# A decoder layer on eight cores: two sets of self-attention stacks, a ring of three chunk pairs, loads on two queues, and a new order of all engines' work

## The chip, the cores and the metric

The kernel runs on one Trainium2 chip, the same program on each of 8 cores, every core with 4 of the 32 batch elements. No data passes between cores. The metric is the device time of the slowest core in microseconds. The median of three runs of the kernel before is 280.78 us (279.4 to 282.49). The granted clock of TensorE has two levels in the records, 1.2 and 2.4 GHz; the profile gives its mean as a share of the upper one.

## The reference

One layer, float32 throughout, model width 256, 16 heads of 16, feed-forward width 1024, 256 tokens per element and 77 of context:

```
xn = adaln(x, cond, ln1);  q, k, v = split(xn @ qkv_w.T);  q, k = rope(q), rope(k)
x  = x + softmax(q k^T / 4) v @ sa_out_w.T                      # A: self-attention
xn = adaln(x, cond, ln2);  q = rope(xn @ q_w.T)
k  = rope(ctx @ k_w.T);    v = ctx @ v_w.T
x  = x + softmax(q k^T / 4) v @ ca_out_w.T                      # B: cross-attention
xn = adaln(x, cond, ln3)
x  = x + gelu(xn @ ffn_w1.T + b1) @ ffn_w2.T + b2               # C: feed-forward
adaln(x) = (x - mean) / sqrt(var + 1e-5) * (1 + gamma) + beta;  gamma, beta = split(cond @ w.T + b)
```

## The kernel before, in words

**Split products.** Every product of TensorE takes operands rounded to the matmul's own 32-bit format. To keep float32 precision each operand is a rounded high part and a remainder (low part), and a product is three: high by high, low by high, high by low. A high part is made by a copy (on ScalarE or VectorE), a low part by a subtraction (on GpSimd, or on VectorE where the time is short). Weights are loaded into `stage`, and `w_lo` has the same place: the remainder overwrites what was loaded. This is done once for ten weights in the order `HIGHS`.

**Self-attention of one batch element (layer "A", batches 0 to 3).** `statistics`, `variance` (VectorE), `power` (GpSimd), `normalise` (ScalarE), a transpose on TensorE, `modulate` (ScalarE) with gamma and beta as columns, then `split_high` and `split_low`, and the products `project(bt, "q")`, `"k"` and `project_values`. `rotate` on VectorE applies the rotation, `rotated_high` and `rotated_low` split the result. SyncE then copies it within the on-chip memory into two stacks, `q_st_A` and `k_st_a`, in which each head pair has its row blocks (high, low and a block for maxima): 12 copies of 128 KB and one that clears rows, counted by `stacked["A"]`. TensorE multiplies the stacks (`scores_self`, 8 calls for 16 maxima), VectorE takes maxima (`maxima_self`), `negate` splits the negated maxima, `max_transpose` turns them, `max_copy` copies them, and `max_rows` on SyncE writes them as rows into `q_st_A`. The second product (`shifted_self`) then gives the scores less their maximum, transposed; `exps` on ScalarE writes 16 blocks into 8 slots of `probs`; `weighted` multiplies by the values with a column of ones; `outputs`, `output_natural`, `divide`, `output_transpose`, `output_high`, `output_low`, `output_product` and `residual` end the layer.

There is one `q_st_A` and one `k_st_a`: the stacks of batch k+1 can be written only after the last `shifted_self` of batch k. `rotate` of a batch also waits until the stacks of the batch before have landed, as it overwrites their source `rot_c`.

**Cross-attention ("B")** is the same with `q_st_B` (6 copies and one that clears) and context keys `k_st_b`, made once for all batches. **Feed-forward ("C")**: `hidden(bt, k)`, k from 0 to 3, gives two chunks of 128 hidden units; `gelu` (ScalarE) writes `h_f`, with two places, `gelu_high` (VectorE) and `gelu_low` (GpSimd, for batch 3 VectorE) write `h_hi` and `h_lo`, which hold all eight chunks of a batch. `feed_forward_out(bt, part)` has 16 parts, token half by token half, into one bank, and `residual(bt, "C")` adds it at the end.

**Order.** Each engine's sequence of calls is written out by hand at the end of its block; every engine works strictly in that order and waits for semaphores. PSUM banks and `probs` slots are assigned to each use and batch by the tables `BANKS` and `PROBS`. All loads, all stack copies and all stores are issued by SyncE and so stand in one queue. Lines that the prediction's steps touch: L360 (loads), L409 (`clear_rows`), L414 (stack copies), L466 (`max_rows`), L904 and L913 (maxima), L858 to L862 (`rotate`), L1061 (split products), L1161 and L1189 (self scores and shifted scores), L1225 (`weighted`), L1274 (second feed-forward product).

## Time and profile before

| | |
|---|---|
| median of the runs | 280.78 us |
| profiled execution | 282.36 us |
| span of its slowest core | 280.6 us |
| TensorE busy | 211.4 us (75%) |
| VectorE | 147.4 us (53%) |
| ScalarE | 130.7 us (47%) |
| GpSimd | 88.6 us (32%) |

The shares are means over the whole span. No engine is full, so the time is set by who waits for whom, and by TensorE's clock, which halves the speed of its work where it is low. Busy time of TensorE counts a slow matmul as longer, so a stretch can be "busy" at half speed; a stretch is to be read with its granted clock beside it.

### The profile page before, as it was taken

Reading aid. Unit: us, or ns where it says so; the run is one execution under the profiler, and the core shown is the slowest. Engines: PE = TensorE matmul, PEld = TensorE weight load, DVE = VectorE, ACT = ScalarE, POOL = GpSimd, SP = SyncE. Lnnn points to the kernel's source line nnn. Section 1 sums busy time; section 2 is a strip of 40 time slices with the busy share of each in tenths; the row PEclk is TensorE's granted clock in tenths of the full one; section 3 lists DMA queues with packets and bytes.
Section 4 is the critical chain, followed back from the end, with each engine's and each line's share of the span. In section 5 each row is a group of like instructions: output and inputs, shape, how many; then the busy total and the mean of one; then the engine's idle time right before and its main releaser. Section 6 shows DMA issues by size and latency. Waiting matters only on the chain.

```text
span 280.6 us, 4694 instructions; the slowest of 8 cores (271.2 to 280.6 us)
## 1 busy us (share of the span) xinstructions
PE 211.4 (75%) x1693; PEld 169.3 (60%) x1693; DVE 147.4 (53%) x346; ACT 130.7 (47%) x249; POOL 88.6 (32%) x90
## 2 busy tenths in 40 slices
PE   7379301839857695991777989899797897897995
PEld 2279101537556583561645859787474897786995
DVE  7269030965218972333894627996266358124160
ACT  2334363037820137431462596665749741784140
POOL 8984158131301330000311134521005364117400
PEclk9759755558986888555775799999999798999799
DMA  6945898100440004043000065002300012100011
GB/s 143 286 165 119 235 291 193 31 5 2 111 123 0 0 7 110 2 134 102 2 5 5 18 187 142 7 5 65 91 8 6 2 52 60 44 0 2 0 40 37
DMA packets 16390, 19.91 MB, mean 71 GB/s; under 512 B 1920, under 2 KB 14416, under 8 KB 16080
## 3 DMA queue, kind: packets, MB, share of 16 engines
q1 hardware_dynamic: 16368, 19.61, 25.1%
q8 instruction: 14, 0.23, 0.4%
q14 instruction: 8, 0.07, 0.1%
HBM read 7.57 MB, written 1.05 MB: 31 GB/s over the span
## 4 chain that ended last, share of the span: by engine, by line
PE 46%; DVE 12%; issue 12%; SPq 10%; DMA 9%; POOL 5%; ACT 5%; DVEq 0%; ACTq 0%; POOLq 0%
PE bank L1061 20%; SPq L414 8%; PE bank L1274 6%; PE bank L1225 5%; DMA stage<-in_w 5%; PE bank L1189 3%; PE bank L1176 2%; PE bank L1234 2%; DVE mx_A L904 2%; DMA q_st_B<-rot_c_c 2%; PE bank L1106 2%; PE bank L1043 2%; PE bank L1161 2%; DVE xr L956 2%; ACT probs L695 2%
## 5 line engine op out<-in xcount | busy, mean ns | idle before, releaser
L695 ACT ACTIVATE probs<-bank 128x512 f32<-128x512 f32 (+1 forms) x96 | 49.3, 614 | 13.9 <-PE bank L1189 11.2
L904 DVE TENSOR_REDUCE mx_A<-bank 128x2 f32<-128x512 f32 x64 | 39.6, 681 | 13.9 <-PE bank L1161 13.9
L1161 PE MATMUL bank<-k_st_a,q_st_A 64*128 64x256 f32 x128 | 17.4, 383 | 20.5 <-DMA q_st_A<-rot_c_q 12.8
L1161 PEld LDWEIGHTS bank<-k_st_a,q_st_A 64*128 64x128 f32 x128 | 12.2, 242 | 26.3 <-DMA q_st_A<-rot_c_q 13.2
L913 DVE TENSOR_REDUCE mx_B<-bank 128x4 f32<-128x308 f32 x32 | 13.7, 474 | 24.9 <-PE bank L1176 24.9
L1225 PE MATMUL bank<-probs,v_a 128*32 128x256 f32 x256 | 19.7, 431 | 2.6 <-ACT probs L695 2.6
L580 POOL TENSOR_TENSOR h_lo<-h_f,h_hi 128x512 fp32r<-128x512 f32 x12 | 15.5, 1297 | 18.2 <-DVE h_hi L967 18.2
L533 POOL TENSOR_TENSOR w_lo<-stage,w_hi 128x512 fp32r<-128x512 f32 (+1 forms) x8 | 16.7, 2086 | 13.0 <-ACT w_hi L616 13.0
L721 ACT ACTIVATE h_f<-bank,small_t 128x256 f32<-128x256 f32 x32 | 13.3, 470 | 16.0 <-PE bank L1061 15.2
L1274 PE MATMUL bank<-w_hi,h_hi 128*128 128x256 f32 x64 | 20.3, 318 | 0.0
L1061 PE MATMUL bank<-t_hi_C,w_hi 128*128 128x256 f32 x64 | 19.2, 300 | 0.5 <-POOL t_lo_C L558 0.5
L1274 PE MATMUL bank<-w_lo,h_hi 128*128 128x256 f32 x64 | 19.4, 304 | 0.0
L1274 PE MATMUL bank<-w_hi,h_lo 128*128 128x256 f32 x64 | 19.4, 303 | 0.0
L1061 PE MATMUL bank<-t_hi_C,w_lo 128*128 128x256 f32 x64 | 18.5, 289 | 0.0
L1061 PE MATMUL bank<-t_lo_C,w_hi 128*128 128x256 f32 x64 | 18.4, 288 | 0.0
L564 POOL TENSOR_TENSOR rot_c_q<-rot_c_q,rot_h_q 128x512 fp32r<-128x512 f32 x3 | 3.8, 1282 | 43.6 <-ACT rot_h_q L679 43.6
L1061 PE MATMUL bank<-w_hi,o_hi 128*128 128x256 f32 x32 | 11.1, 346 | 8.3 <-DVE o_lo L947 8.3
L616 ACT ACTIVATE w_hi<-stage 128x512 fp32r<-128x512 f32 (+1 forms) x10 | 8.7, 881 | 17.1 <-DMA stage<-in_wca 7.2
L956 DVE TENSOR_TENSOR xr<-bank,xr 128x512 f32<-128x512 f32 x12 | 8.3, 689 | 15.8 <-PE bank L1274 11.1
L1189 PE MATMUL bank<-q_st_A,k_st_a 64*128 64x256 f32 x128 | 15.0, 350 | 1.9 <-ACT probs L695 1.5
L646 ACT ACTIVATE t_f<-bank,gb 128x256 f32<-128x256 f32 x24 | 12.2, 561 | 8.3 <-PE bank L1106 5.7
L1189 PEld LDWEIGHTS bank<-q_st_A,k_st_a 64*128 64x128 f32 x128 | 10.6, 217 | 7.6 <-ACT probs L695 3.7
(163 smaller groups left out, 561.9 us busy)
## 6 DMA issues: line engine op xcount, KB each, us to landing
k_st_a<-rot_h_k SPq DMA_DIRECT2D x16, 128.0 KB
stage<-in_w SPq DMA_DIRECT2D x2, 1024.0 KB, 12.1
q_st_A<-rot_h_q SPq DMA_DIRECT2D x16, 128.0 KB
q_st_B<-rot_h_c SPq DMA_DIRECT2D x16, 128.0 KB
lnw_s<-in_lnw SPq DMA_DIRECT2D x3, 512.0 KB, 8.4
xr<-in_x SPq DMA_DIRECT2D x4, 256.0 KB, 8.6
k_st_a<-rot_c_k SPq DMA_DIRECT2D x8, 128.0 KB
q_st_A<-rot_c_q SPq DMA_DIRECT2D x8, 128.0 KB
```

Source lines behind the costliest of these rows:

```text
L414: sp.dma_start(dst[slot:P:BLK, :, :].bitcast(f32), src).then_inc(signal, 16)
L533: g.tensor_tensor(w_lo[:, columns(name)], stage[:, columns(name)], w_hi[:, columns(name)].bitcast(f32), ALU.subtract).then_inc(w_lo_ready[ ...
L580: g.tensor_tensor(h_lo[:, 2 * k:2 * k + 2, :], h_f[:, k % 2, :].rearrange("p (c n) -> p c n", c=2), h_hi[:, 2 * k:2 * k + 2, :].bitcast(f3 ...
L695: s_.activation(probs[0:rows, PROBS[f"{s}{k}"][bt], :], bank(f"{s}shift{k}", bt)[0:rows, :], ACT.Exp, scale=SCALE).then_inc(p_done[s].sem, 1)
L904: v.reduce_max(mx["A"][:, t, par, pair:pair + 2], bank(f"Ascore{k}", bt).rearrange("p (a n) -> p a n", a=2), AX.X).then_inc(mx_done["A"].s ...
L913: v.reduce_max(mx["B"][:, t, :, 2 * c:2 * c + 2].rearrange("p q a -> p a q"), bank(f"Bscore{k}", bt)[:, 0:4 * LCP].rearrange("p (a q n) -> ...
L956: v.tensor_tensor(acc, bank("Fout" if s == "C" else s + "out", bt), acc, ALU.add).then_inc(res_done[s].sem, 1)
L1061: last = mm(out_, l, r, start=(k == 0), stop=(k == n - 1))
L1161: last = mm(o[par][:, j * L:(j + 1) * L], q_st["A"][r, 2 * c + j, t * P:(t + 1) * P], k_st_a[r, 2 * c + j, :], start=True, stop=True)
L1189: last = mm(o[par][:, t * L:(t + 1) * L], k_st_a[r, pair, t * P:(t + 1) * P], q_st["A"][r, pair, :], start=True, stop=True)
L1225: last = mm(o[VW * j:VW * (j + 1), :], l, r, start=(t == 0), stop=(s == "B" or t == NT - 1))
L1274: last = mm(o[:, t * D:(t + 1) * D], h_[:, f, t * P:(t + 1) * P], w__[:, f, :], start=(f == 0 and n == 0), stop=(f == NF - 1 and n == 2))
```

## The change

1. `q_st` and `k_st` for layer A come in two sets; batch bt uses set bt % 2, and its copies wait for the shifted scores of batch bt - 2. Clearing rows has a semaphore of its own (`cleared`), so `stacked["A"]` counts 12.
2. `h_f` and `h_lo` share one place, as do `t_f` and `t_lo` of each layer: remainders are written over what they are the remainder of. `h_f`/`h_lo` and `h_hi` are a ring of 3 chunk pairs instead of 2 places and a whole batch. `gelu` waits until the product of the pair three before has been made; `modulate` waits until the products of the batch before have used `t_f`.
3. `feed_forward_out(bt, k)` takes both token halves of a pair, into two banks; the last residual and the stores are in halves.
4. Ten loads are issued by ScalarE at its start, eleven by SyncE.
5. Normalisation of 0A, 0B, 0C and 3C is on VectorE, from one `xn` for all layers; the two small steps of `variance` take constants as second tensors.
6. `probs` has 6 slots. The rows of ones are copied by one copy of 4 rows a stack. Clears of the stacks are on GpSimd in another order; `q_st_B` lies where context buffers were and is cleared after they are used.
7. All orders, `BANKS` and `PROBS` are new. Batches 0 to 3 of self-attention come closer together, and batch k+1 is scored among the shifted scores of batch k; the first feed-forward block starts after the scores of the last self-attention and of cross-attention 2.

```diff
-NSLOT = 8
+NSLOT = 6
+NRING = 3
...
+        def overlaid(name, low_name, shape):
+
+            with nc.sbuf_tensor(name, shape, f32) as full:
+                pass
+            return full, sb(low_name, shape, f32r)
...
+        h_f, h_lo = overlaid("h_f", "h_lo", [P, NRING, 2, L])
+        h_hi = sb("h_hi", [P, NRING, 2, L], f32r)
...
+        def ring(bt, k):
+            return (NF // 2 * bt + k) % NRING
...
             def stack_keys_high(bt):
                 sp.wait_ge(*rhi_done["k"].at(bt))
-                if bt == 0:
-                    sp.wait_ge(zeroed["kA"], 1)
+                if bt < 2:
+                    sp.wait_ge(zeroed[f"kA{bt}"], 1)
                 else:
-                    sp.wait_ge(*shifted["A"].at(bt - 1))
+                    sp.wait_ge(*shifted["A"].at(bt - 2))
...
+            load_input(0); load_small(); load_weight("q"); load_weight("k"); load_weight("v"); load_input(1)
+            load_context(); load_weight("ck"); load_weight("cv"); load_weight("sa"); load_weight("cq")
+            clear_rows(0, "A"); ones_rows(0); clear_rows(1, "A"); ones_rows(1); ones_rows(2)
+            stack_queries_high(0, "A", "q"); stack_queries_low(0, "A", "q"); stack_keys_high(0); stack_keys_low(0)
+            stack_context_keys(0); stack_context_keys(1); stack_queries_high(1, "A", "q")
+            stack_queries_low(1, "A", "q"); max_rows(0, "A"); stack_keys_high(1); stack_keys_low(1)
+            clear_rows(0, "B"); clear_rows(2, "A"); max_rows(1, "A"); stack_queries_high(2, "A", "q")
+            stack_keys_high(2); stack_queries_low(2, "A", "q"); stack_keys_low(2); clear_rows(3, "A")
+            stack_queries_high(0, "B", "c"); max_rows(2, "A"); stack_queries_low(0, "B", "c")
...
+            stack_queries_low(3, "B", "c"); store(0, 0); store(0, 1); max_rows(3, "B"); store(1, 0); store(1, 1)
...
+            def zero_cross_queries():
+                pool.wait_ge(*v_ready["B"].at(B - 1))
+                pool.wait_ge(kx_proj, 2)
+                pool.wait_ge(ctx_lo, 1)
+                g.memset(q_st["B"][:].bitcast(f32), 0.0).then_inc(zeroed["qB"], 1)
...
             def gelu(bt, k):
                 act.wait_ge(*f1.at(bt, k + 1))
...
+                before = NF // 2 * bt + k - NRING
+                if before >= 0:
+                    bt_, k_ = before // (NF // 2), before % (NF // 2)
+                    act.wait_ge(*(proj_out["C"].at(bt_) if k_ == NF // 2 - 1 else f2.at(bt_, k_ + 1)))
...
+            load_norm_weight(0); load_rope(); load_norm_weight(1); load_norm_weight(2); load_input(2)
+            load_weight("ca"); load_weight("w1"); load_bias(); load_weight("w2"); load_input(3)
...
+                v.tensor_tensor(nmean[s][:], mv[s][:, :, 0], minus_one[:], ALU.mult)
+                v.tensor_tensor(ve[s][:], mv[s][:, :, 1], eps_t[:], ALU.add).then_inc(var_done[s].sem, 1)
...
+            def normalise(bt, s):
+                dve.wait_ge(*nmr_done[s].at(bt))
+                if XN_USE[s][bt]:
+                    dve.wait_ge(*ln_t[XN_USE[s][bt][0]].at(XN_USE[s][bt][1]))
+                for t in range(NT):
+                    v.tensor_scalar(xn[:, t, :], xr[:, bt, t, :], mv[s][:, t, 0:1], rstd[s][:, t:t + 1],
+                                    ALU.subtract, ALU.mult).then_inc(xn_done[s].sem, 1)
...
+            def feed_forward_out(bt, k):
+                o = [fill(f"Fout{t}", bt) if k == 0 else bank(f"Fout{t}", bt) for t in range(NT)]
+                pe.wait_ge(*hlo_done.at(bt, k + 1))
+                weights("w2", bt)
+                (wh, wl), r = w_["w2"], ring(bt, k)
+                for t in range(NT):
+                    for j in range(2):
+                        ts = slice(t * P, (t + 1) * P)
+                        hh, hl = h_hi[:, r, j, ts], h_lo[:, r, j, ts]
...
+            weighted(0, "A", 0); shifted_self(0, 4); scores_self(1, 0); weighted(0, "A", 1); scores_self(1, 1)
+            shifted_self(0, 5); norm_transpose(3, "A"); scores_self(1, 2); shifted_self(0, 6); weighted(0, "A", 2)
...
+            output_natural(3, "B", 1); hidden(2, 2); output_transpose(3, "B"); hidden(2, 3); output_product(3, "B")
+            feed_forward_out(1, 3); feed_forward_out(2, 0); feed_forward_out(2, 1); norm_transpose(3, "C")
+            feed_forward_out(2, 2); feed_forward_out(2, 3)
```

## Rows read from the trace of the kernel before

**Rows 1.** Cores: span from first to last instruction, mean granted clock.

```profile
core 4: 280.6 us, clock 0.811
```

**Rows 2.** Stretches of core 4: busy time and instructions of each engine, granted clock, DMA.

```profile
core 4: us, PE busy (x) PEld busy (x) DVE busy (x) ACT busy (x) POOL busy (x), PEclk, DMA share, GB/s
...
28.20:47.90 19.70, 2.31 (x22) 1.31 (x20) 2.35 (x8) 8.67 (x14) 10.19 (x6) 0.59 0.91 244
47.90:157.00 109.10, 81.01 (x577) 59.92 (x577) 63.79 (x139) 39.64 (x77) 19.29 (x18) 0.69 0.16 43
101.30:137.00 35.70, 25.56 (x165) 17.37 (x163) 14.76 (x32) 14.01 (x26) 4.10 (x4) 0.62 0.25 70
157.00:277.30 120.30, 108.15 (x984) 93.03 (x982) 62.74 (x161) 71.90 (x140) 37.69 (x37) 0.95 0.15 42
```

**Rows 3.** TensorE's waits: releaser, total us, times, longest.

```profile
PE bank L1161 <- DMA q_st_A<-rot_c_q: 12.8, 1, 12.8
PE bank L1061 <- DVE o_lo L947: 8.3, 3, 5.9
```

**Rows 4.** SyncE's issues: start, duration, copy, count.

```profile
34.09 1.29 SPq L414 DMA_DIRECT2D q_st_A<-rot_c_q  x2
```

**Rows 5.** The chain that ended last, in order: start, duration, step.

```profile
30.14 13.72 DMA stage<-in_w
...
81.35 2.41 DMA k_st_a<-rot_c_k
...
265.55 5.76 PE bank L1061 x48
271.31 5.98 PE bank L1274 x48
277.32 0.69 DVE xr L956
```

**Rows 6.** Main-memory traffic of the span, from the page.

```profile
HBM read 7.57 MB, written 1.05 MB: 31 GB/s over the span
```

**Rows 7.** VectorE's instructions in order: start, duration, line, shapes, idle before.

```profile
48.74 9.66 DVE L904 TENSOR_REDUCE mx_A<-bank 128x2 f32<-128x512 f32 x16 [11.34 <-PE bank L1161]
...
63.72 0.69 DVE L858 TENSOR_TENSOR rot_c_q<-bank,rope_t 128x512 f32<-128x512 f32 x1 [2.93 <-PE bank L1061]
...
65.38 0.42 DVE L862 TENSOR_TENSOR rot_c_q<-rot_c_q,rot_s 128x256 f32<-128x256 f32 x1
...
76.91 0.26 DVE L936 RECIPROCAL rden<-bank 128x16 f32<-128x16 f32 x1 [1.05 <-PE bank L1234]
...
77.82 0.42 DVE L938 TENSOR_TENSOR o_n<-bank,rden 128x256 f32<-128x256 f32 x1
...
91.84 0.74 DVE L825 BATCH_NORM_STATS2 stats_B<-xr 128x6 f32<-128x256 f32 x2
...
92.98 0.16 DVE L837 TENSOR_SCALAR ve_B<-mv_B 128x2 f32<-128x2 f32 x1
...
234.64 3.18 DVE L913 TENSOR_REDUCE mx_B<-bank 128x4 f32<-128x308 f32 x8 [0.73 <-PE bank L1176]
```

**Rows 8.** TensorE's steps at the upper clock level.

```profile
139.80 0.74 PE L1161 MATMUL bank<-k_st_a,q_st_A 64*128 64x256 f32 x8
...
160.11 1.07 PE L1225 MATMUL bank<-probs,v_a 128*32 128x256 f32 x16
...
168.87 1.05 PE L1234 MATMUL bank<-ident,o_st 128*128 128x128 f32 x8
```

**Rows 9.** Gelu of pair 0 of batch 3 and its remainder on VectorE.

```profile
267.03 0.84 ACT L721 ACTIVATE h_f<-bank,small_t 128x256 f32<-128x256 f32 x2 [5.43 <-PE bank L1061]
...
268.36 0.69 DVE L975 TENSOR_TENSOR h_lo<-h_f,h_hi 128x512 fp32r<-128x512 f32 x1
```

**Rows 10.** A small VectorE operation and the GpSimd clear beside it.

```profile
5.16 1.85 DVE L837 TENSOR_SCALAR ve_A<-mv_A 128x2 f32<-128x2 f32 x1
5.16 1.82 POOL L515 MEMSET k_st_a<- 1x2048 f32 x1
```

More of the change, by code:

```diff
@@ L491, in _ @@
+            sp.wait_ge(*out_stored.at(B - 1))
         @block.gpsimd
@@ L978, in _ @@
[L978 to L981 removed]
+                r = ring(bt, k)
+                v.tensor_tensor(h_lo[:, r], h_f[:, r], h_hi[:, r].bitcast(f32), ALU.subtract)\
+                    .then_inc(hlo_done.sem, 1)
@@ L1007, in _ @@
-            maxima_self(3, 3); residual(2, "A"); statistics(2, "B"); maxima_self(3, 4); gelu_high(0, 3)
-            variance(2, "B")
-            for k in range(5, 12):
+            divide(0, "A", 0); split_high(2, "A"); divide(0, "A", 1); maxima_self(1, 14); maxima_self(1, 15)
+            negate(1, "A"); output_low(0, "A"); rotate(2, "q"); rotate(2, "k"); residual(0, "A")
+            statistics(0, "B"); variance(0, "B"); normalise(0, "B"); split_high(0, "B")
+            for k in range(4):
+                maxima_self(2, k)
@@ new lines, in _ @@
+            rotate(0, "c")
+            for k in range(4, 14):
+                maxima_self(2, k)
+            split_high(3, "A"); maxima_self(2, 14); maxima_self(2, 15); negate(2, "A"); rotated_low(0, "c")
+            divide(1, "A", 0); divide(1, "A", 1); rotate(3, "q"); rotate(3, "k")
+            for k in range(4):
+                maxima_cross(0, k)
+            output_low(1, "A")
+            for k in range(4, 8):
+                maxima_cross(0, k)
+            negate(0, "B"); residual(1, "A"); statistics(1, "B"); variance(1, "B")
@@ L1028, in _ @@
-            gelu_high(3, 3); gelu_low(3, 3); residual(3, "C")
+                maxima_cross(1, k)
+            negate(1, "B"); split_high(2, "B"); divide(0, "B", 1); output_low(0, "B"); rotate(2, "c")
+            residual(0, "B"); statistics(0, "C"); variance(0, "C"); normalise(0, "C"); maxima_cross(2, 0)
+            maxima_cross(2, 1); maxima_cross(2, 2); split_high(0, "C")
+            for k in range(3, 7):
+                maxima_cross(2, k)
+            divide(3, "A", 0); divide(3, "A", 1); maxima_cross(2, 7); negate(2, "B"); divide(1, "B", 0)
```

808 lines of the change are left out of this document (379 added, 429 removed), and 3 rows, old and new, of the table XN_USE.

## The prediction

> **What bounds the kernel now.** I read the views in the order in which they narrow the question: the clock and span of the cores, busy time by stretch, TensorE's waits, SyncE's issues around the longest wait, the chain of waits, and then single steps for prices. The slowest core spans 280.6 us [rows 1]; the profiled execution took 282.36 us, so 1.8 us lie around the span, and it is 1.6 us above the median of 280.78. My sum is made against this execution.
>
> The stretches show two kernels in one [rows 2]. From 157 us on TensorE is busy 108.15 of 120.3 us at a granted clock of 0.95, near its upper level of 2.4 GHz. Before that it is not: 2.31 us busy out of 19.7 between 28.2 and 47.9, then 81.01 of 109.1 at a mean clock of 0.69, with a stretch (101.3 to 137) at 0.62, not far from the lower level of 1.2 GHz. VectorE is busy 63.79 of the 109.1 us, ScalarE 39.64: nobody is full. The attention part is a serial chain that starves all engines.
>
> The waits say of what [rows 3]: the largest is 12.8 us for the stacked queries of batch 0; the second, 8.3 us, is the output product behind `o_lo`, which stands on VectorE behind `rotate` of the next batch, which waits for the stacks of the batch before. SyncE's issues explain the first: the last two copies of the query stack are issued from 34.09 to 35.38 [rows 4], and the scores start at 47.9, 12.5 us later. In the chain of waits the same kind of copy takes 2.41 us when nothing is queued ahead, and a one-megabyte weight load issued just before the stack takes 13.72 [rows 5]. So the stack stood behind loads. The same chain ends with the two halves of the last feed-forward block, 5.76 and 5.98 us.
>
> **The change, stage 1: until batch 0 is scored (47.9 now).** Ten loads go to ScalarE's queue, so that behind SyncE's own loads only the stacks stand. The loads read 7.57 MB [rows 6]; counted from the code, SyncE's queue keeps 2.6 MB and adds 12 stack copies of 128 KB (1.57 MB) before scoring. The rate of the full stretch is 244 GB/s at a DMA share of 0.91 [rows 2], 260 for a share near 1. If the two queues share evenly, SyncE's 4.2 MB are through when 8.4 MB are: 32 us, after some 3 us until data flows: 35 us. Bounds: without fair sharing all 9.2 MB go first, at 244 GB/s and 3 us, 41; with free engines issue sets it (q and k are rotated by about 24, as now; the last six copies at 1.29/2 us each [rows 4], plus 2.41): 30. I take 35, since the loads on both queues are of one kind. SyncE first waits for GpSimd to clear the second key stack; nothing stands behind it but the stacks themselves, and the rotated queries come later than that clear.
>
> The row behind that choice is the 12.5 us of the stack queued behind loads of its own queue. The Trainium skill, "DMA: Bandwidth & Descriptors", section "Issuing engines are not separate DMA queues", speaks against the change: issuing from several engines only saves issue time, since all run on the same 16 DMA engines. By that alone stage 1 would end at the 41 us of the upper bound.
>
> ScalarE now issues ten DMAs ahead of its first arithmetic: at 1.29/2 each [rows 4] some 6 us, hidden until the first norm product, which needs its half megabyte of weights anyway; now it needs them too. If its queue should fill, ScalarE is held some 5 us longer; that stays inside the bound of 41.
>
> **Stage 2: from there to the first feed-forward product.** With two sets of stacks, batch k+1 may be stacked and scored while batch k is shifted; the new order scores all four A batches first, with cross-attention 0 to 2 between. VectorE carries most here. Its list in the new order, priced by [rows 7]: 64 self maxima at 9.66/16, 38.6 us; 9 rotations (three batches of q and k, c of 0 to 2) of 2.1 us from 63.72 to 65.80, 18.9; 24 cross maxima at 3.18/8, 9.5; five pairs of divisions at 1.33 (76.91 to 78.24), 6.7; five statistics with variance at 1.3 (91.84 to 93.14), 6.5; eight residuals and `o_lo` at 0.61, 4.9; splits, negations, one low part and two of the moved normalisations, 6.7. Sum 92 us. TensorE's work beside it is 90 us at full clock (below), so neither is much over the other.
>
> What does not go: one batch's dependence from negated maxima through transpose, copy and row DMA (2.4), to shift, and the keys of the next batch. SyncE works in order. `max_rows(0,"A")` stands before `stack_keys_high(1)`, so batch 1 is scored after 9.7 of maxima, 2.5 of negation and `rotate(1,"k")`, 1.3 of rounding and 3.9 + 2.4 of issues and landing, 20 us after batch 0 and not 10: VectorE, with work of its own in it, idles 5 us. Batch 2's keys wait for `rotate(2,"k")` after maxima 1: 5 more; batch 3 and the cross stacks (`stack_queries_high(0,"B")` stands ahead of `max_rows(2,"A")`, TensorE and ScalarE wait for both) 8. 18 us together. GpSimd's new wait in `zero_cross_queries` has `rotated_low(1,"k")` behind it, but the values it waits for are copied when the maxima end, a little before `rotate(1,"k")` is done.
>
> The clock: 90 us of work would take 130 at the 0.69 of the same part now, and 95 at 0.95. I take the middle, 0.82, or 110 us. VectorE's 92 + 18 covers that only if the two interleave perfectly; I add 8 us. Stage 2: 118 us, until 153.
>
> **Stage 3: the rest.** TensorE's work at full clock, from single steps [rows 5, 8]: 516 instructions of projections and first feed-forward products at 5.76/48 (0.12 us), 192 second feed-forward ones at 5.98/48, 384 weighted at 1.07/16, 320 of 64 rows at 0.74/8, 64 cross scores and some 150 transposes at 1.05/8. Less 60 products already done by 35 us: 55 + 24 + 26 + 30 + 28, about 162 us. After 153 stand four FFN blocks (4 x 11.74 = 47) and of attention cross 3, half of 2, ends of 1 and A3, 25: 72. That leaves the 90 above. The last 120 us of now give 0.90 busy times 0.95 clock, 0.85: 72/0.85 = 85, until 238. The ring of three pairs makes gelu of a pair wait for the product of three pairs earlier. In the end run, pair 3's gelu starts after `feed_forward_out(3,0)`; the gelus, the cast and the subtraction take 2.02 us (267.03 to 269.05) [rows 9], the two products before its use 2 x 5.98/4, 3.0: hidden, with 1 us to spare; without that cover it would cost the 2 us once. Six probability slots instead of eight are hidden too, since an exponential waits for the weighted product 6 exponentials (3.6 us) back. From the last matmul to the end 3.3 us [rows 5]; halved residual and stores save 0.3.
>
> **Small edits.** Four normalisations go from ScalarE to VectorE, which I price as the statistics on the same tiles, 0.74 a pair [rows 7]. The two small variance operations become two-tensor operations on constants: `ve_A` took 1.85 us beside a GpSimd memset and ended with it, where `ve_B` took 0.16 [rows 10, 7]. Together they are worth between 0 and 2 us early on, less than the span between my bounds of stage 1, and I count nothing. The ones and zeros by fewer, wider copies and the eight half stores change SyncE's count by a few issues of 0.64 us, ahead of nothing late: `max_rows(3,"B")` stands behind two stores of batch 0, which is finished first.
>
> The 1.85 us fit the Trainium skill, "SBUF — State Buffer", section "Who interferes with whom": VectorE's two-port modes and GpSimd hold one port pair exclusively. The rule turns against the new normalisations, which are of that kind; each could wait for one GpSimd step, and if all four did so with a weight split the gain of these edits would be gone.
>
> **Sum:** 35 + 118 + 85 + 3 = 241 us of core span, + 1.8 = 243. For waits of single microseconds that the new order brings on the slowest of eight cores, and which I have not listed, I add 2: 245.
>
> **Rivals.**
> (a) TensorE goes dense at once: idle gaps end, the clock stays up. Then 162 us of work at 0.90 from 35 on: 215, + 5 = 220. For it: the clock of 0.95 after 157. Against: VectorE's 92 us and the in-order SyncE. Chance 0.10.
> (b) The clock in attention is that of the worst stretch now (0.62 [rows 2]): 90/0.62 = 145 instead of 118, 272 us. For it: the same light products of 64 rows; against: fewer gaps. Chance 0.14.
> (c) Loads don't share and ScalarE is held: +6 to +11, 251 to 256. Chance 0.10.
> (d) Slower than before. The place is the attention stage with all feed-forward work moved behind it: no dense work is left there to hold the clock. At the lower level throughout, 90 us become 180, 62 more than 118, or 307. It decides from 37 us of loss, when stage 2 takes 155: each us of work at the lower level costs one more, so 65 of the 90 must run there. Against: [rows 2] has 0.69 even with the idle gaps. Chance 0.05.
> (e) The second set of stacks brings nothing since the chain of keys is as late as ever: gain from stage 1 alone, 270. Chance 0.06; the wait of 8.3 us for `o_lo` would stay.
> The forecast case, 232 to 256, has 0.55.
>
> **Numbers.** Predicted 245. The range of 230 to 274 takes in (c), (e) and (b) and leaves out (a), (d) and the ends of (b) and of the forecast: some 0.2. What a measurement can tell from no change is about 1%. Faster by over 1%: 0.91; within 1%: 0.03; slower: 0.06.
>
> **What would show it.** First `Ascore` at 30 to 41 us instead of 47.91 (stage 1). Batch 1 scored some 20 us later, and the wait of TensorE for `o_lo` below 3 us (stage 2). First `h_f` near 155 us. Clock of the stretch 50 to 150 at 0.75 or more. The last 85 us at 90% busy. If the gain is small, I expect the clock of attention below 0.7; if first scores are at 41, sharing failed. The forecast is wrong in kind if VectorE is neither busy nor next to full in 50 to 150 us.

## The result, and the profile after

The changed kernel takes **248.07 us** (median of 4 runs, 246.0 to 248.84) beside 280.78 us of the kernel before on the same chip, a ratio of 0.882 with a 95% interval of 0.873 to 0.891. The prediction was 245, 230 to 274. In some executions the cores of one die (0 to 3 or 4 to 7) show a lower granted clock and take over 1% longer, or the whole run lies over 1.5% above the fastest of its kernel: every run time here is the median of the other executions. The profiled execution took 248.84 us, the span of its slowest core (2) is 246.8; beside [rows 1] the cores lie between 239.0 and 246.8.

The total is near, its parts are not. First the stretches of the changed kernel, core 2 (columns as in [rows 2]: length, then busy time and instructions of TensorE, its weight loads, VectorE, ScalarE, GpSimd, then granted clock, DMA share, GB/s), then two steps of TensorE (start, duration, step) and the first feed-forward product of the kernel before, and two steps of the chain of waits:

```profile
0.00:42.70 42.70, 22.48 (x127) 16.08 (x127) 24.31 (x50) 14.59 (x26) 24.37 (x40) 0.72 0.83 225
42.70:174.00 131.30, 110.26 (x966) 81.42 (x967) 98.04 (x210) 72.02 (x140) 36.19 (x30) 0.83 0.22 63
174.00:244.20 70.20, 68.54 (x604) 63.44 (x602) 38.09 (x99) 40.10 (x78) 28.12 (x27) 1.00 0.08 25
```
```profile
42.68 0.99 PE L1218 MATMUL bank<-k_st_A,q_st_A 64*128 64x256 f32 x12 [0.99 <-DMA k_st_A<-rot_c_k]
172.27 0.36 PE L1117 MATMUL bank<-t_hi_C,w_hi 128*128 128x256 f32 x1
```
```profile
169.68 0.36 PE L1061 MATMUL bank<-t_hi_C,w_hi 128*128 128x256 f32 x1
```
```profile
6.19 20.95 DMA stage<-in_wck
...
238.47 5.77 PE bank L1332 x48
```

Batch 0 is scored at 42.68 (before 47.91), the first feed-forward product starts at 172.27, the last ends at 244.24. The three stages are therefore 42.7, 129.6 and 72.0 us; the prediction had 35, 118 and 85. Two stages were longer than said, by 7.7 and 11.6, one shorter by 13.0. In the kernel before, the same three stages are 47.9, 121.8 and 107.6 us [rows 5]: stage 1 is 5 us shorter now, stage 2 is 8 us longer with more of the attention in it, and the gain shows as 36 us in stage 3, which is left with less. In the stretch of 131.30 us TensorE is busy 84% of the time where [rows 2] had 74%, and VectorE 98.04 us; the last 70 us are 98% busy at the full granted clock.

TensorE's waits (releaser, total us, times, longest), against [rows 3]:

```profile
PE bank L1162 <- DVE xn L888: 11.3, 3, 10.2
PE bank L1117 <- DVE mx_A L951: 4.5, 1, 4.5
PE bank L1152 <- ACT gb_t L670: 4.0, 2, 3.6
PE bank L1202 <- DVE nm_A L971: 3.3, 2, 1.8
PE bank L1246 <- DMA q_st_A<-m_rows_t: 2.8, 1, 2.8
PE bank L1233 <- DMA q_st_B<-rot_c_c: 2.6, 3, 1.8
PE bank L1218 <- DMA k_st_A<-rot_c_k: 2.6, 3, 1.2
```

The 12.8 us for the stack and the 8.3 for `o_lo` are gone. What is new are two waits behind VectorE. VectorE's own rows (start, duration, step, idle before) and GpSimd's beside them show what kind they are:

```profile
10.12 6.91 DVE L888 TENSOR_SCALAR xn<-xr,mv_A,rstd_A 128x256 f32<-128x256 f32 x2 [0.66 <-POOL nmr_A L603]
44.04 4.08 DVE L908 TENSOR_TENSOR rot_c_q<-rot_c_q,rot_s 128x256 f32<-128x256 f32 x1
48.05 0.41 DVE L909 TENSOR_TENSOR rot_c_q<-rot_c_q,rot_s 128x256 f32<-128x256 f32 x1
48.38 7.48 DVE L951 TENSOR_REDUCE mx_A<-bank 128x2 f32<-128x512 f32 x12
```
```profile
10.02 4.37 POOL L558 MEMSET k_st_b<- 128x1248 f32 x4
14.33 0.12 POOL L573 MEMSET v_a<- 128x32 f32 x1
14.39 0.15 POOL L574 MEMSET v_b<- 77x64 f32 x1
14.48 0.17 POOL L576 MEMSET v_a<- 128x16 f32 x2
14.57 0.26 POOL L578 MEMSET v_b<- 77x16 f32 x4
14.76 1.80 POOL L554 MEMSET k_st_A<- 128x2048 f32 x1
42.10 5.74 POOL L583 TENSOR_TENSOR w_lo<-stage,w_hi 128x512 fp32r<-128x512 f32 x2
```

The moved normalisation of batch 0, two instructions, takes 6.91 us and ends 0.5 us after GpSimd's 13 clears are through (16.56). One half of a rotation takes 4.08 us, the other half, of the same shape, 0.41; the long one ends 0.3 us after GpSimd's low part of `w1` (the second of the two instructions in the last line, of 128x2048, 4.50 us from 43.3). So batch 0 was scored early and its maxima begin no earlier than before (48.38, [rows 7] has 48.74).

The third new thing is in the loads: from issue to landing (name, queue, count, size, median us) they are slower than in the kernel before, where `wck` took 8.9 us. `wck` stands in the chain of waits with 20.95 us: ScalarE rounds in order and waits for it.

```profile
stage<-in_wq SPq DMA_DIRECT2D x1, 256.0 KB, 9.8
stage<-in_wck SPq DMA_DIRECT2D x1, 256.0 KB, 21.0
stage<-in_wcq SPq DMA_DIRECT2D x1, 256.0 KB, 27.1
stage<-in_w ACTq DMA_DIRECT2D x2, 1024.0 KB, 21.6
```

### The profile page after: what moved, and what is told of

The parts are those of the page before. It is cut to its first block, busy times and chain, and to the rows that moved or that the text cites. A ratio compares the mean times of both kernels' runs of the same rounds, so it can differ in the third digit from the quotient of the medians.

```text
span 246.8 us, 4713 instructions; the slowest of 8 cores (239.0 to 246.8 us)
## 1 busy us (share of the span) xinstructions
PE 201.3 (82%) x1693; PEld 160.9 (65%) x1693; DVE 160.9 (65%) x359; ACT 126.7 (51%) x241; POOL 88.7 (36%) x96
## 4 chain that ended last, share of the span: by engine, by line
PE 45%; DMA 18%; SPq 15%; DVE 13%; issue 3%; ACT 3%; POOL 1%; DVEq 0%; ACTq 0%
PE bank L1117 18%; SPq L452 13%; DMA stage<-in_wck 8%; PE bank L1282 6%; DMA k_st_A<-rot_c_k 6%; PE bank L1332 5%; DVE mx_A L951 5%; PE bank L1218 3%; PE bank L1233 3%; DMA q_st_B<-rot_c_c 3%; SPq L380 2%; PE bank L1259 2%; PE bank L1291 2%; DVE rot_c_q L908 2%; PE bank L1162 2%
## 5 line engine op out<-in xcount | busy, mean ns | idle before, releaser
L951 DVE TENSOR_REDUCE mx_A<-bank 128x2 f32<-128x512 f32 x64 | 39.8, 680 | 12.5 <-PE bank L1218 12.3
L1246 PE MATMUL bank<-q_st_A,k_st_A 64*128 64x256 f32 x128 | 16.5, 368 | 4.2 <-DMA q_st_A<-m_rows_t 2.8
L1218 PE MATMUL bank<-k_st_A,q_st_A 64*128 64x256 f32 x128 | 15.6, 342 | 4.5 <-DMA k_st_A<-rot_c_k 2.6
L1332 PE MATMUL bank<-w_hi,h_hi 128*128 128x256 f32 x64 | 18.6, 290 | 0.0
L1162 PE MATMUL bank<-ident,xn 128*128 128x128 f32 x48 | 9.4, 328 | 11.3 <-DVE xn L888 11.3
L1246 PEld LDWEIGHTS bank<-q_st_A,k_st_A 64*128 64x128 f32 x128 | 11.6, 234 | 10.7 <-issue 5.4
L1218 PEld LDWEIGHTS bank<-k_st_A,q_st_A 64*128 64x128 f32 x128 | 10.5, 208 | 10.9 <-issue 4.7
L1019 DVE CAST h_hi<-h_f 128x512 fp32r<-128x512 f32 x16 | 8.2, 510 | 13.3 <-ACT h_f L767 13.3
L1162 PEld LDWEIGHTS bank<-ident,xn 128*128 128x128 f32 x48 | 6.4, 167 | 14.0 <-issue 11.8
L1117 PE MATMUL bank<-t_hi_A,w_hi 128*128 128x256 f32 x32 | 11.8, 370 | 3.6 <-DVE t_lo_A L899 2.6
L608 POOL TENSOR_TENSOR t_lo_A<-t_f_A,t_hi_A 128x512 fp32r<-128x512 f32 x3 | 3.8, 1265 | 28.9 <-DVE t_hi_A L894 28.9
```

The costliest lines, as they stand in the source:

```text
L951: v.reduce_max(mx["A"][:, t, par, pair:pair + 2], bank(f"Ascore{k}", bt).rearrange("p (a n) -> p a n", a=2), AX.X).then_inc(mx_done["A"].s ...
L1117: last = mm(out_, l, r, start=(k == 0), stop=(k == n - 1))
L1162: last = tr(o[:, c * L + t * P:c * L + (t + 1) * P], xn[:, t, c * P:(c + 1) * P], ident[:])
L1218: last = mm(o[par][:, j * L:(j + 1) * L], q_st[f"A{bt % 2}"][r, 2 * c + j, t * P:(t + 1) * P], k_st[bt % 2][r, 2 * c + j, :], start=True, ...
L1246: last = mm(o[par][:, t * L:(t + 1) * L], k_st[bt % 2][r, pair, t * P:(t + 1) * P], q_st[f"A{bt % 2}"][r, pair, :], start=True, stop=True)
L1332: last = mm(o[t][:, 0:D], h_, w__[:, 2 * k + j, :], start=(k == 0 and j == 0 and n == 0), stop=(k == NF // 2 - 1 and j == 1 and n == 2))
```

## The experiments

Twelve kernels, each timed beside the kernel before. Time is that of the slowest of eight cores. Since the cores of one run differ by 2 to 10 us in span, the table also has the span of the middle core (median of the eight, then of the runs). Starts are those of the profiled slowest core; two of e8 are left out, and of e9 only the length of one maximum is used. In the changed kernel the scores of batch 0 start at 40.2 to 42.7 on its eight cores, so smaller differences in that column say nothing.

| kernel | us | ratio to before, 95% | middle core | batch 0 scored | maxima 0 begin | first feed-forward product |
|---|---|---|---|---|---|---|
| changed | 248.07 | 0.882 (0.873 to 0.891) | 241.8 | 42.7 | 48.4 | 172.3 |
| e1_port_gap | 247.13 | 0.875 (0.869 to 0.882) | 242.1 | 39.9 | 48.0 | 172.0 |
| e2_one_queue | 241.85 | 0.856 (0.851 to 0.860) | 236.9 | 41.3 | 43.4 | 165.2 |
| e3_scores_after | 264.27 | 0.938 (0.931 to 0.944) | 259.2 | 40.8 | 47.6 | 190.0 |
| e4_single_set | 289.64 | 1.026 (1.021 to 1.031) | 285.0 | 40.2 | 47.0 | 212.0 |
| e5_late_loads | 245.06 | 0.871 (0.850 to 0.891) | 240.1 | 48.0 | 50.1 | 168.5 |
| e6_split_low | 242.72 | 0.861 (0.842 to 0.880) | 238.7 | 40.3 | 43.7 | 166.9 |
| e7_one_queue_big_behind | 241.70 | 0.857 (0.831 to 0.884) | 235.4 | 33.2 | 35.2 | 165.2 |
| e8_before_two_queues | 275.83 | 0.982 (0.959 to 1.006) | 271.6 | | 44.2 | |
| e9_half_maxima | 243.97 | 0.869 (0.856 to 0.881) | 239.9 | | | |
| e10_queue_port_split | 242.29 | 0.862 (0.852 to 0.871) | 237.4 | 41.3 | 43.4 | 163.7 |
| e11_high_parts_later | 249.84 | 0.892 (0.884 to 0.901) | 243.3 | 31.8 | 33.8 | 169.8 |
| e12_loads_behind_row | 236.84 | 0.843 (0.836 to 0.849) | 233.3 | 31.2 | 33.5 | 158.7 |

From the start of the first feed-forward product to the end of the last, the changed kernel and each of its variants in this column takes 71.8 to 72.0 us, so what separates them arises before that product.

### Where the gain comes from: e3 and e4

e3 keeps both sets of stacks but scores batch k+1 only behind the shifted and weighted products of batch k; e4 takes the second set away as well (all `bt % 2` of set A become 0, copies wait for the shifted scores of batch bt - 1, and each row of maxima is issued ahead of the next batch's copies).

```diff
-            weighted(0, "A", 0); shifted_self(0, 4); scores_self(1, 0); weighted(0, "A", 1); scores_self(1, 1)
...
+            weighted(0, "A", 0); shifted_self(0, 4); weighted(0, "A", 1)
...
+            for k in range(7):
+                scores_self(1, k)
...
```

> The changed kernel with both sets of stacks, but TensorE scores batch k+1 only after all shifted scores and weighted products of batch k. Theory 1 (the gain is the interleaving of score and shift, which needs both sets): each of three batch steps loses some 5 to 8 us, 262 to 272 us. Theory 2 (the gain is in the early stacks alone, the copies off the path): 248 to 254 us.

> As e3_scores_after, and with one set of self-attention stacks: copies of batch k+1 wait for the last shifted scores of batch k, as in the kernel before. All else is the changed kernel. Theory 1: three times the issue of 12 copies and a landing, 7.7 + 2.4 us, less what hides, comes on the path on top of e3: 15 to 25 us more than e3, 278 to 292 us in all, near the kernel before. Theory 2 (orders of the feed-forward part and the ring carry the gain): 255 to 265 us.

Measured 264.27 and 289.64, theory 1 in both. The order is worth 16 us, the second set another 25: with one set the changed kernel is slower than the kernel before, by 2.6%. In e4 TensorE's largest wait is the one that the second set removes:

```profile
PE bank L1218 <- DMA k_st_A<-rot_c_k: 22.9, 3, 7.8
PE bank L1282 <- ACT probs L740: 8.0, 9, 1.9
PE bank L1218 <- DVE mx_A L951: 6.9, 7, 1.6
```

It is 22.9 us beside 2.6. e3 has no such wait, and starts the maxima of batch 1 at 77.06 where the changed kernel does at 69.82. So the two sets of stacks and the order that uses them carry the gain. What the ring, the moved normalisations and the halved last steps are worth by themselves was not tried; e4 has them all, and is not faster than the kernel before.

### The early normalisation: e1

GpSimd waits for the normalisation of batch 0 before it clears the context keys.

```diff
             def zero_context_keys(k):
+                if k == 0:
+                    pool.wait_ge(*xn_done["A"].at(0))
```

> The changed kernel, with one wait added on GpSimd: it starts to clear the context keys only after VectorE has normalised batch 0. Theory 1 (the port pair): in the changed kernel the two normalising instructions took 6.91 us beside back-to-back clears and the first transpose came at 17.2 us; here they take 1 us or less, the transpose comes at about 11 to 12, and the first self scores come 3 to 5 us earlier than 42.7; the run takes 243 to 246 us instead of 248. Theory 2 (startup is set by the loads): the normalisation is short but the first scores stay at 42 to 43, as the stack copies land when the loads are through; 247 to 249 us. Rival 3: no effect on the 6.91 us, so it was not the clears.

Measured 247.13, and the middle core did not move (242.1, 241.8): neither the 243 to 246 of theory 1 nor quite theory 2, as the scores start at 39.9, within what the cores of the changed kernel differ by. The step itself is repaired:

```profile
8.66 0.73 DVE L890 TENSOR_SCALAR xn<-xr,mv_A,rstd_A 128x256 f32<-128x256 f32 x2 [1.01 <-POOL nmr_A L605]
```

0.73 us in place of 6.91, TensorE's first transpose at 9.54 instead of 17.17. But `wck` still takes 21.1 us to land the stack copies are issued from 28.8 (29.3 before the repair), and one half of the rotation still takes 4.71 us beside `w_lo`, so the maxima begin at 48.0. The long step cost VectorE 6.2 us and nothing of it was on the path.

### The loads: e2, e5, e8

e2 issues all 21 loads on SyncE, in order of need, all ahead of the stacks.

```diff
-            load_input(0); load_small(); load_weight("q"); load_weight("k"); load_weight("v"); load_input(1)
-            load_context(); load_weight("ck"); load_weight("cv"); load_weight("sa"); load_weight("cq")
+            load_input(0); load_small(); load_norm_weight(0); load_weight("q"); load_weight("k"); load_rope()
+            load_weight("v"); load_input(1); load_context(); load_weight("ck"); load_norm_weight(1)
+            load_weight("cv"); load_weight("sa"); load_weight("cq"); load_norm_weight(2); load_input(2)
+            load_weight("ca"); load_weight("w1"); load_bias(); load_weight("w2"); load_input(3)
...
```

> The changed kernel with all 21 loads on SyncE's queue, those of ScalarE merged by need and all ahead of the stack copies. Theory 1 (queues share the 16 DMA engines): the last stack copy of batch 0 lands behind all 7.57 MB, near 41 to 44 us, little later than now (42.6), and the early loads land sooner, so the time is 246 to 250. Theory 2 (the second queue lets the stacks past the loads): first self scores at 48 or later, 253 to 256 us.

Measured 241.85, 6 us better than two queues and below what either theory allowed. The loads, and then GpSimd's low part of `w1` and the half of the rotation that had stalled:

```profile
stage<-in_wq SPq DMA_DIRECT2D x1, 256.0 KB, 6.6
stage<-in_wck SPq DMA_DIRECT2D x1, 256.0 KB, 9.2
stage<-in_w SPq DMA_DIRECT2D x2, 1024.0 KB, 17.4
```
```profile
35.32 4.50 POOL L585 TENSOR_TENSOR w_lo<-stage,w_hi 128x2048 fp32r<-128x2048 f32 x1
42.70 0.42 DVE L908 TENSOR_TENSOR rot_c_q<-rot_c_q,rot_s 128x256 f32<-128x256 f32 x1
```

`wq` 6.6 against 9.8, `wck` 9.2 against 21.0: with two queues, loads of which most are not needed for 50 us or more share the DMA engines with those that are waited for. The stacks, which the second queue was to free, come no later in one queue (41.34 against 42.68): their copies are issued from 23.0 instead of 29.3 us, but behind all loads. The 6 us come mainly from something that neither theory looked for. `w1` is rounded earlier, GpSimd has its low part done at 39.8, before the rotation begins at 41.4, and on every core both halves take 0.42 or 0.43 us; the maxima of batch 0 begin at 43.4 instead of 48.4. e6 and e10 below show how much of the 6 us that is.

e5 keeps two queues, but ScalarE issues seven of its ten loads behind its first arithmetic.

```diff
-            load_norm_weight(0); load_rope(); load_norm_weight(1); load_norm_weight(2); load_input(2)
-            load_weight("ca"); load_weight("w1"); load_bias(); load_weight("w2"); load_input(3)
-            norm_product_copy(0); weight_high("q"); modulate(0, "A"); weight_high("k"); weight_high("v")
+            load_norm_weight(0); load_rope(); load_norm_weight(1)
+            norm_product_copy(0); weight_high("q"); modulate(0, "A"); load_norm_weight(2); load_input(2)
+            weight_high("k"); weight_high("v"); load_weight("ca"); load_weight("w1")
...
+            modulate(1, "A"); rotated_high(0, "k"); load_bias(); load_weight("w2"); load_input(3)
...
```

> Still two queues, but ScalarE issues only the norm weights of layers 0 and 1 and the rope table at its start; its other seven loads come behind its first arithmetic. Theory 1, sharing of the 16 engines by loads that are needed later is what costs: weight ck lands in 9 to 12 us instead of 21, stage 1 and the whole go as with all loads in one queue by order of need, 241 to 243 us. Theory 2, two queues in themselves (more descriptors in turn, an order that mixes) are slower than one: no more than 1 us below the changed kernel, 247 to 249. If w1 and w2 then come too late for ScalarE, which waits for them in its order, the first exponentials are late and the time is above 249.

Measured 245.06, 3 us below the changed kernel with intervals that overlap, where theory 1 had 241 to 243. `wck` lands after 11.3 us, as theory 1 says, but the loads now run into the stack copies, and TensorE waits for those:

```profile
48.02 2.26 PE L1219 MATMUL bank<-k_st_A,q_st_A 64*128 64x256 f32 x16 [8.50 <-DMA k_st_A<-rot_c_k]
```

Batch 0 is scored at 48.0. The step that was to show which theory holds was confirmed, the time was not: holding loads back moved the collision instead of ending it.

e8 gives the kernel before its loads on two queues, with SyncE's eleven in the order of the changed kernel, and nothing else. The loads that stood between the key stack and the query stack of batch 0 are thereby gone from SyncE's queue.

```diff
-            weight_high("q"); weight_high("k"); normalise(0, "A"); norm_product_copy(0)
+            for dst, src, signal in (...):
+                act.dma_start(dst, src).then_inc(signal, 16)
+            weight_high("q"); weight_high("k"); normalise(0, "A"); norm_product_copy(0)
```

> The kernel before, with nothing changed but that the same ten loads go to ScalarE's queue ahead of its first arithmetic. Theory 1, what the old kernel lacked was a queue free for the stacks: the wait of 12.8 us for the query stack falls to 5 to 8 us, batch 0 is scored at 41 to 43, and the time falls by 4 to 6 us, to 275 to 278. Theory 2, sharing delays the early loads by as much as it frees the stacks: scores stay at 46 to 49, time 280 to 284.

Measured 275.83, ratio 0.982 with an interval that ends at 1.006, so the time is not clear of noise; the maxima of batch 0 begin at 44.17 instead of 48.74, and the middle core gains 4.8 us, which points to theory 1. The key stack is issued later than before (32.87 instead of 21.88), the query stack no longer stands behind megabyte loads. Whether moving those loads behind it in one queue would do more in the old kernel was not tried.

### The low parts in pieces: e6

```diff
-                g.tensor_tensor(w_lo[:, columns(name)], stage[:, columns(name)], ...)
+                whole = columns(name)
+                for a in range(whole.start, whole.stop, 512):
+                    part = slice(a, a + 512)
+                    last = g.tensor_tensor(w_lo[:, part], stage[:, part], ...)
...
```

> Changed kernel, but GpSimd makes the low parts of the weights w1 and w2 in pieces of 512 columns instead of 2048. Theory 1, VectorE stands behind a whole GpSimd instruction when it loses the port pair: the 4.08 us addition in the rotation of q of batch 1 falls to 1.5 or less, maxima of batch 0 begin some 3 us earlier, and the time falls by 2 to 3 us, to 245 to 246. Theory 2, VectorE stands until a whole row of back-to-back GpSimd instructions is through: the addition still takes about 4 us and the time stays at 247.5 to 249.

Measured 242.72, below the 245 to 246 of theory 1. The stalled half of the rotation, and the first maximum:

```profile
41.98 0.42 DVE L911 TENSOR_TENSOR rot_c_q<-rot_c_q,rot_s 128x256 f32<-128x256 f32 x1
42.32 1.49 DVE L912 TENSOR_TENSOR rot_c_q<-rot_c_q,rot_s 128x256 f32<-128x256 f32 x1
43.73 0.68 DVE L954 TENSOR_REDUCE mx_A<-bank 128x2 f32<-128x512 f32 x1
```

One piece takes GpSimd 1.3 us, and VectorE now stands for one piece (1.49, and 1.48 or 1.49 on each of the eight cores) and not for one whole low part (4.08). The middle core gains 3.1 us, about what theory 1 gave; of the slowest core's 5.3 the rest is no more than what cores of one run differ by (below).

### Is VectorE's list the limit of stage 2? e9

Each self maximum reads half a row of scores and takes 0.42 instead of 0.68 us; the number subtracted is then not the true maximum.

```diff
-                             bank(f"Ascore{k}", bt).rearrange("p (a n) -> p a n", a=2), AX.X)
+                             bank(f"Ascore{k}", bt).rearrange("p (a n) -> p a n", a=2)[:, :, 0:L // 2], AX.X)
```

> Changed kernel, but each of the 64 self-attention maxima of VectorE reads only the first half of each row of scores (so the subtracted number is not the true maximum). That takes about 0.3 us from each, some 20 us from VectorE, all of it in the stretch from first scores to the first feed-forward product; TensorE's work is unchanged. Theory 1, VectorE's list sets that stretch (the forecast's 92 + 18): 12 to 20 us faster, 228 to 236. Theory 2, TensorE sets it (110 us busy of 131 in that stretch) and VectorE only where a batch's chain begins, at most some 2 to 3 us for each of batches 0 and 1: 2 to 6 us faster, 242 to 246.

Measured 243.97, the middle core 1.9 us better. The edit takes 64 x 0.26, 17 us and not 20 from VectorE, and 2 to 4 of them come back. Theory 1's 12 to 20 us are ruled out: VectorE's list doesn't set the stage. That it counts where a batch's chain begins fits theory 2's numbers and e6; e9 alone doesn't show the place.

### Putting the pieces together: e7, e10, e11, e12

e7 is e2 with `ca`, `w1`, `b2`, `w2` and the input of batch 3 behind the stack copies of batch 0.

```diff
             stack_queries_high(0, "A", "q"); stack_queries_low(0, "A", "q"); stack_keys_high(0); stack_keys_low(0)
+            load_weight("ca"); load_weight("w1"); load_bias(); load_weight("w2"); load_input(3)
```

> All loads on SyncE by order of need as in the one-queue run, but ca, w1, b2, w2 and the input of batch 3 stand behind the stack copies of batch 0, as in the kernel before. Theory 1, stage 1 ends when the stack copies land and these are delayed by loads ahead: the first scores come at 37 to 38.5 us instead of 41.3 and the time is 238 to 240. Theory 2, the stack copies wait for rotations and for the issue of twelve copies (the last at 34.5 us), and ScalarE then stands for w1 and w2 in its order: first scores at 37 to 39 but the first exponentials later, time 242 to 246.

Measured 241.70, as e2; the middle core is 1.5 us better. Scores of batch 0 come at 33.2, earlier than either theory had them, and the first feed-forward product at 165.22 against 165.20 in e2: eight microseconds won at the start, none of them left there. ScalarE (start, duration, step, idle before) shows who took them:

```profile
34.27 0.63 ACT L665 ACTIVATE w_hi<-stage 128x512 fp32r<-128x512 f32 x1 [7.73 <-DMA stage<-in_wca]
39.11 1.91 ACT L665 ACTIVATE w_hi<-stage 128x2048 fp32r<-128x2048 f32 x1 [3.60 <-DMA stage<-in_w]
```

It works in order, and the roundings of `ca` and `w1` stand ahead of the context keys, the cross values and the rounded queries of batch 1. Theory 2 had the right mechanism.

e10 is e2, e1 and e6 in one.

> Three repairs in one: all loads on SyncE in order of need, GpSimd waits for the first normalisation ahead of its clears of the context keys, and the low parts of w1 and w2 in pieces of 512 columns. Theory 1, the gains of one queue (6 us) and of the pieces (5 us) are separate: 236 to 238. Theory 2, both ended at the same thing, maxima of batch 0 at 43.4 and 43.7 instead of 48.4 (in the one-queue run the 4 us stall was absent already): 241 to 242.5, and the early gap of GpSimd alone adds at most 1.

Measured 242.29, the middle core at 237.4: no better than e2 alone, as theory 2 had it. The gains of one queue and of the pieces are for the most part one gain, seen twice: both let the maxima of batch 0 begin near 43.5. Beside e6, which has the pieces and two queues, one queue brings 0.4 us by the slowest core and 1.3 by the middle one. So the slow landing of the early loads cost little by itself in this kernel; the stalled rotation cost most of the 6 us.

e11 is e10 with the loads of e7, and the roundings of `ca`, `w1` and `w2` moved among and behind the exponentials of batch 0; GpSimd makes their low parts later too.

```diff
-            weight_high("cv"); norm_product_copy(2); weight_high("ca"); context_keys_high(); weight_high("w1")
-            normalise(2, "A"); values_cross(0); rotated_high(1, "q"); weight_high("w2"); values_cross(1)
+            weight_high("cv"); norm_product_copy(2); context_keys_high()
+            normalise(2, "A"); values_cross(0); rotated_high(1, "q"); values_cross(1)
...
+            normalise(3, "A"); outputs(0, "A", 0); weight_high("ca")
...
```

> As the three repairs together, but ca, w1, b2, w2 and the input of batch 3 are issued behind the stack copies of batch 0, ScalarE rounds ca, w1 and w2 only between the exponentials and after the outputs of batch 0, and GpSimd makes their low parts after it has those of the rotated keys of batch 2. In the run with the big loads behind, maxima of batch 0 began at 35.2 us but ScalarE stood 7.7 and 3.6 us for these weights with the context keys and values behind it. Theory 1, that wait cost what the early scores had gained: now maxima 0 begin at 35 to 36, those of batch 1 at 58 to 60 instead of 63 to 65, and the time is 235 to 238. Theory 2, the chain after batch 0 (projection of the keys of batch 1, its rotation, its stack) is what counts and it is as late as before: 241 to 244.

Measured 249.84, worse than the changed kernel and outside both theories. What held the chain is a thing that neither had. Scores at 31.8, maxima done at 43.7; then:

```profile
29.86 0.59 SPq L380 DMA_DIRECT2D stage<-in_wca  x1
30.50 0.45 SPq L380 DMA_DIRECT2D stage<-in_w  x1
46.73 0.60 SPq L505 DMA_DIRECT2D q_st_A<-m_rows_t  x1
```
```profile
57.08 2.37 PE L1253 MATMUL bank<-q_st_A,k_st_A 64*128 64x256 f32 x16 [11.86 <-DMA q_st_A<-m_rows_t]
```

The 32 KB row of maxima, issued at 46.73, keeps the shifted product waiting until 57.08. In its queue are ahead of it 2.6 MB of loads, twelve copies of context keys and the query stack of batch 1. An early copy had put a later, smaller one in its own shadow.

e12 differs from e11 in the place of those loads: behind the row of maxima of batch 0 and the key stack of batch 1; `ca`, `w1` and `w2` are rounded still later, GpSimd's low parts of them stand one split further back, and x of batch 3 comes with the early loads.

```diff
             stack_queries_low(1, "A", "q"); max_rows(0, "A"); stack_keys_high(1); stack_keys_low(1)
+            load_weight("ca"); load_weight("w1"); load_bias(); load_weight("w2")
...
```

> As the run with the high parts later, with one difference in kind: ca, w1, b2 and w2 are issued not ahead of the row of maxima of batch 0 but behind it and behind the key stack of batch 1 (the input of batch 3 comes with the early loads), and are rounded behind that (w1 and w2 after ten exponentials of batch 1). In the run with the high parts later the row copy was issued at 46.7 us behind 2.6 MB of such loads and TensorE stood 11.9 us for it. Theory 1, that queue was the whole fault: the wait for the row falls to about 3 us, first maxima at 34 to 36, first cast of the feed-forward ring (h_hi) at 160 to 165 instead of 173.6, time 232 to 239. Theory 2, what is won early is given back where batch 1 begins (its keys hang on a rotation behind the maxima of batch 0 and on projections behind transposes): h_hi at 167 to 170, time 240 to 243 as with one queue alone.

Measured **236.84** (235.12 to 238.45), ratio 0.843 with 0.836 to 0.849: 4.5% below the changed kernel, and better than both kernels of this case. Theory 1 holds in its numbers: the wait for the row, the first cast `h_hi` at 162.5, and the time. SyncE's issues, TensorE's steps and the stretch up to the feed-forward products:

```profile
44.46 0.60 SPq L505 DMA_DIRECT2D q_st_A<-m_rows_t  x1
51.08 0.58 SPq L380 DMA_DIRECT2D stage<-in_wca  x1
```
```profile
31.23 2.27 PE L1224 MATMUL bank<-k_st_A,q_st_A 64*128 64x256 f32 x16 [2.53 <-DMA k_st_A<-rot_c_k]
46.66 0.98 PE L1252 MATMUL bank<-q_st_A,k_st_A 64*128 64x256 f32 x12 [2.63 <-DMA q_st_A<-m_rows_t]
```
```profile
34.00:163.00 129.00, 110.24 (x973) 80.75 (x974) 93.70 (x211) 76.17 (x144) 36.82 (x35) 0.85 0.28 83
```

The row's wait is 2.63 us, batch 0 is scored 11.5 us earlier than in the changed kernel, and 11.2 us come out at the end. What e12 also moves (the roundings and low parts of the three weights, the load of batch 3) was not tried by itself; of the 13 us between e11 and e12 the row's wait names 9.2.

## Why the prediction was right, and where it was not

**Stage 1, 35 us; measured 42.7.** The step that failed is "if the two queues share evenly, SyncE's 4.2 MB are through when 8.4 MB are: 32 us". By an even share SyncE's 2.6 MB of loads would be through when 5.2 MB are, at 23 us by the prediction's own rate. The last of them, `wcq`, is issued at 8.1 and takes 27.1 us, to 35.2, no earlier than ScalarE's last load (35.0): the smaller queue did not get through sooner. So `wck` took 21 us, not 9, and ScalarE's roundings, the rotated queries and the stack copies shifted with it; the last copies are issued from 35.8 to 37.0 us where the step had the queue empty by then. The moved normalisation was costed at nothing. It took 6.9 us, and e1 shows that nothing was indeed what it cost the end, in this kernel, because the loads were later. The 42.7 lie 1.7 beyond the bound of 41 (40.2 on the earliest core). There the text had written that scores at 41 would mean that sharing failed; e2, with nothing shared, has 41.3. The turn it had not seen is that the queues did share, and that this took from the loads that were needed. e7 shows what does move this stage: with 2.6 MB fewer ahead of the stacks it ends at 33.2. The Trainium skill, "DMA: Bandwidth & Descriptors", section "Issuing engines are not separate DMA queues", which the prediction weighed and left aside, says that transfers of all issuing engines run on the same 16 DMA engines and interleave. By that rule a second queue gains issue time alone, and in stage 1 the traces agree: 42.7 us with two queues, 41.3 with one, and 21.0 against 9.2 us for one and the same load. It would have put stage 1 at the 41 us of the upper bound, nearer than the 35 taken.

**Stage 2, 118 us; measured 129.6.** Of its terms the work and the clock held: 90/0.82 = 110 us of TensorE, measured 110.26 busy at 0.83 in 131.30 us. The term that failed is "I add 8 us", the idle time: it is 21. The waits of that stretch name 4.5 for the bank that the stalled maxima free, 3.3 for negated maxima, 2.8 for the row, 5 for stacks, the rest in small ones. The step "batch 1 is scored 20 us after batch 0" is where it shows: 26.3. It had assumed that the maxima begin with the scores; they began 5.7 us later, behind the rotation with its 4.08 us. "Next to full" for VectorE held as a number (98 of 131 us) but not as a cause: e9 took 17 us away for 2 to 4. The 4.08 us are of the kind that the prediction feared for the normalisations; it did not look for a rotation beside `w_lo` of `w1`. Both steps stood in the kernel before, where the longest such half took 1.10 us.

**Stage 3, 85 us; measured 72.0.** The work was right to 2 us: 70.3 busy where it had 72. The step that failed is "72/0.85": it took the density of the old last 120 us, which had attention mixed into the feed-forward blocks, 12 idle us and a clock of 0.95. Now most attention is done by then, TensorE is idle 1.7 us in all, and the clock is 1.00. That the mix made the difference is a reading: no run put the old mix back.

**The sum.** 35 + 118 + 85 + 3 against 42.7 + 129.6 + 72.0 + 2.6: the errors are +7.7, +11.6, -13.0 and -0.4, together +5.9; less the 2 us for unlisted waits, which these terms now contain, that is the 4 us between 245 and the profiled 248.84 (3 to the median). The total came out near because errors of two kinds cancelled, which is luck, not because the steps were right.

**The signs.** First scores within 30 to 41: no. Batch 1 after 20 us: no, 26.3. The wait for `o_lo` below 3: yes, gone. First `h_f` near 155: no, 175. Clock of 50 to 150 at 0.75 or more: yes, 0.84. The last 85 us at 90%: yes, more.

**The rivals.** (e), that the second set brings nothing, is refuted by e4: 25 us. (c), that loads don't share, was nearly opposite: they share, to the harm of the needed ones; that e2 gains 6 us, the size (c) had, is a coincidence, as most of it is the stalled rotation. (d) and (b), a low clock in attention, did not occur in the mean, though part of it is there: 43 to 70 us is at 0.67. (a) was the right picture for stage 3 alone.

## What to carry to other kernels

Sort loads by when they are needed, over all queues together (here that alone was worth about 1 us, but e12 rests on it), and ask of every copy that is moved forward which small late copy it now stands before; the last copies of a chain (here 32 KB of maxima) are the ones to protect. A stage's density belongs to its mix of work: price it by its own work and by what it waits for, not by the share of an old stretch that held something else. After removing the largest wait, look at the first instruction behind it and see which engine holds it, since that is where e2 and e6 found the same 5 us. And before a gain is put down to the thing that was edited, look for what else it moved in time: e2 edited loads, and gained by an addition on VectorE.

## What the runs showed of the hardware that was not expected

**One VectorE step can stand for many GpSimd steps.** In the changed kernel's profiled run the first of the two normalising instructions took 6.59 us on five cores, as long as all 13 clears; on the other three (0, 3 and 6) the two took 2.26 and 1.30 us beside the same clears, so VectorE got in between. Beside `w_lo` it stood for one instruction on all eight cores (4.08 to 4.72 us beside one of 4.50; with pieces of 1.3 us, 1.49). What decides between the two cases at the clears was not tried. The Trainium skill, "SBUF — State Buffer", section "Who interferes with whom", calls the shared port pair an exclusive lock, held by whoever comes first for its whole instruction. The rotations agree with that, and so do the three cores; the 6.59 us of the five are more than one instruction of GpSimd, and there the measurement decides.

**The clock differs between cores of one run, and the slowest core is the time.** In the changed kernel's profiled run the cores have mean clocks of 0.861 to 0.914 and spans of 246.8 to 239.0, in this order at both ends. From 69 to 98 us, with nearly the same work, TensorE ran at 0.85 on core 2 and at 0.95 on core 5:

```profile
69.00:98.00 29.00, 24.86 (x222) 17.03 (x222) 20.10 (x43) 17.28 (x34) 5.97 (x6) 0.85 0.20 58
69.00:98.00 29.00, 23.01 (x230) 16.50 (x223) 20.37 (x45) 17.63 (x35) 5.96 (x6) 0.95 0.20 58
```

What decides which core gets it stays open. It is why a difference of 2 or 3 us between two of these kernels should be read from the middle core too: e6 gains 5.3 by the slowest and 3.1 by the middle one, e7 stands level with e2 by the slowest and 1.5 below it by the middle.
